# A six-stage perceiver block on one core: last head summed in place, one small copy moved to VectorE, exponentials by 512 keys, expert weights split one stage ahead, result stored in halves

**Trace summary.** How to read it: one execution, slowest core, us unless ns; L and a number is a source line. 1 busy time by engine, 2 the same in 40 slices (tenths; PEclk the granted TensorE clock), 3 DMA queues, 4 the chain that set the end, 5 groups by cost and what they waited for, 6 DMA issues and landing times. The chain is left out here.

```text
span 1499.6 us, 26977 instructions
## 1 busy us (share of the span) xinstructions
PE 1405.1 (94%) x10737; PEld 854.5 (57%) x10737; DVE 1147.4 (77%) x1594; ACT 955.0 (64%) x1754; POOL 108.3 (7%) x99
## 2 busy tenths in 40 slices
PE   2999999999999999999498999999989899998998
PEld 1533333333333333333246899999977764567997
DVE  5999999999999999981456666666667546876665
ACT  1288888888888888889155455545533631775453
POOL 8301111111111011100000000000000000000000
PEclk9999999999999999999799999999999999999999
DMA  7333465554444443317402654545536523102541
GB/s 171 106 47 99 105 159 139 140 136 101 99 111 87 108 86 97 96 30 97 115 0 85 245 205 168 198 180 179 199 126 281 224 92 134 64 1 92 206 185 66
DMA packets 35166, 189.72 MB, mean 127 GB/s; under 512 B 7624, under 2 KB 8048, under 8 KB 23024
## 3 DMA queue, kind: packets, MB, share of 16 engines
q1 hardware_dynamic: 34864, 188.01, 42.0%
q10 hardware_dynamic: 192, 0.20, 0.1%
HBM read 163.50 MB, written 21.54 MB: 123 GB/s over the span
## 5 line engine op out<-in xcount | busy, mean ns | idle before, releaser
L408 DVE TENSOR_REDUCE pm<-bank 128x1 f32<-128x1024 f32 x512 | 621.6, 1223 | 32.1 <-PE bank L484 29.4
L454 ACT ACTIVATE probs<-bank 128x512 f32<-128x512 f32 x1024 | 550.3, 599 | 62.8 <-PE bank L501 2.7
L484 PE MATMUL bank<-kst,qst 50*128 50x512 f32 x1024 | 372.1, 461 | 28.9 <-DMA kst<-kscratch 22.4
L501 PE MATMUL bank<-qst,kst 50*128 50x512 f32 x1024 | 368.6, 448 | 4.0 <-DVE pm L408 0.8
L514 PE MATMUL bank<-probs,vext 128*32 128x256 f32 x3840 | 306.5, 391 | 1.9
L501 PEld LDWEIGHTS bank<-qst,kst 50*128 50x128 f32 x1024 | 151.0, 184 | 215.8 <-ACT probs L454 196.1
L1140 PE MATMUL bank<-e_xhi,e_hi 128*128 128x256 f32 (+1 forms) x784 | 222.1, 283 | 3.0 <-DVE e_lo L1081 2.5
L1140 PE MATMUL bank<-e_xhi,e_lo 128*128 128x256 f32 (+1 forms) x784 | 222.1, 283 | 0.0
L1140 PE MATMUL bank<-e_xlo,e_hi 128*128 128x256 f32 (+1 forms) x784 | 222.1, 283 | 0.0
L514 PEld LDWEIGHTS bank<-probs,vext 128*32 128x32 f32 x3840 | 76.0, 107 | 173.5 <-issue 96.8
L484 PEld LDWEIGHTS bank<-kst,qst 50*128 50x128 f32 x1024 | 148.9, 189 | 44.0 <-DMA kst<-kscratch 22.4
(11 more groups left out here) (204 smaller groups left out, 1512.3 us busy)
## 6 DMA issues: line engine op xcount, KB each, us to landing
raw<-wall SPq DMA_DIRECT2D x34, 1536.0 KB, 6.6
kst<-kscratch SPq DMA_DIRECT2D x192, 128.0 KB, 4.5
raw<-wall SPq DMA_DIRECT2D x10, 2304.0 KB, 8.6
kscratch<-ksplit SPq DMA_DIRECT2D x16, 1024.0 KB, 4.3
kraw<-ctx_rows SPq DMA_DIRECT2D x16, 512.0 KB, 4.0
vraw<-ctx_vt SPq DMA_DIRECT2D x16, 512.0 KB, 4.8
ctxT<-ctxT SPq DMA_DIRECT2D x8, 1024.0 KB, 11.8
nat<-ctx_chunks SPq DMA_DIRECT2D x6, 1024.0 KB, 22.2
```

Of the source, the lines that this page charges most:

```text
L408: nc.vector.tensor_reduce(pm[:, h % 2, r % 4, r // 4:r // 4 + 1], bank[:, 2 * (r % 2):2 * (r % 2) + 2, :], AX.XY, ALU.max).then_inc(pre_re ...
L454: nc.scalar.activation(probs[:, (XT * h + n) % PR, :], bank[:, bank_of(h, n), :], ACT.Exp, scale=XSCALE).then_inc(probs_ready, 1)
L484: ins = nc.tensor.matmul(bank[:, 2 * (r % 2) + j, :], qst[64 * j:64 * j + KR, h, tt * P:tt * P + P], kst[64 * j:64 * j + KR, h % 2, c * 51 ...
L501: nc.tensor.matmul(bank[:, bank_of(h, n), :], kst[64 * j:64 * j + KR, h % 2, m * P:m * P + P], qst[64 * j:64 * j + KR, h, :], start=True, ...
```

**Old kernel.**

| | before |
|---|---|
| median of 3 runs | 1500.22 us (1500.02 to 1500.85) |
| the profiled execution's own time | 1501.39 us |
| its span | 1499.6 us |
| TensorE busy | 1405.1 us (94%) |
| VectorE busy | 1147.4 us (77%) |
| ScalarE busy | 955.0 us (64%) |
| maxima of the first stage (VectorE, L408), 512 of them | 621.6 us |
| exponentials of the first stage (ScalarE, L454), 1024 | 550.3 us |

**Task.**

```python
def xattn0(qkv, y):                       # 16 heads of 16 "channels", 8192 keys each, 512 queries
    q = qkv.reshape(bs * 16, ch, length)
    k = v = y.reshape(bs * 16, ch, -1)
    weight = softmax(einsum('bct,bcs->bts', q * scale, k * scale))
    return einsum('bts,bcs->bct', weight, v).reshape(bs, -1, length)

x = x + xattn0(layernorm(x), ctx)                 # ctx: 4096 x 512
x = x + attn0(layernorm(x), wq, wk, wv, wo)       # 16 heads of 32, rotary, causal
x = x + ffn0(layernorm(x), ...)                   # 32 experts of 256 (6 chosen by sigmoid gate) + shared 512
x = x + xattn1(layernorm(x), ctx, mask)           # softmax(x ctx^T / sqrt(512) | mask) ctx
x = x + attn1(layernorm(x), Wq, bq, ..., Wo, bo)  # 32 heads of 64, 8 for keys and values, biases, causal
x = x + ffn1(layernorm(x), ...)                   # 8 experts of 352 (2 chosen by softmax gate) + shared 704
```

**Change tried.**

- First stage, start: the high part of the first head's keys is stored and loaded before the rest part is there; the second half of the keys is loaded only when the first has landed; ScalarE loads the table of the square root before it waits for the keys; the small operations of the first norm are tensor_scalar instead of tensor_tensor.
- First stage, each head: of the two copies that put the turned maxima beside the queries, ScalarE keeps one and VectorE takes the other.
- First stage, end: heads 8 to 13 are loaded back before the last head's pass ends, and the last head doesn't go through memory: two matmuls with a selection matrix add its four groups.
- Second cross attention: exponentials by 512 keys instead of 1024, in another order with the splits.
- Second self attention: the wait for biases and tables is VectorE's and no longer TensorE's; two half pieces of the first expert unit are split in its last steps.
- Second expert stage: one unit is ready when it begins, and weights are split four units ahead instead of three.
- The result is stored in two halves, each when it is summed, in the last block.

```diff
 def norm_dve:
+    if k == 0:
+        for a in range(TA):
+            ins = nc.vector.tensor_scalar(g.std[:, a, :], g.rstd[:, a, :], g.rstd[:, a, :], None, ALU.mult)
+        link(ins)
...
 def cross_attention_0, SyncE:
+            def load_rows(h, half, rows):
+                row, part = rows
+                keys = kscratch[h, part].rearrange("(c s) n -> c (s n)", c=XC)
+                for j in range(2):
...
-            store_split(0)
-            load_stack(0, 0)
+            sp.wait_ge(split_step, 1)
+            sp.dma_start(kscratch[0, 0], ksplit[:, 0, :].bitcast(F32)).then_inc(first_high_stored, 16)
+            sp.wait_ge(split_step, 2)
+            sp.dma_start(kscratch[0, 1], ksplit[:, 1, :].bitcast(F32)).then_inc(split_stored, 16)
+            sp.wait_ge(first_high_stored, 16)
+            load_rows(0, 0, K_ROWS[0])
+            load_rows(0, 0, K_ROWS[2])
+            sp.wait_ge(split_stored, 16)
+            load_rows(0, 0, K_ROWS[1])
+            sp.wait_ge(stack_lo[0], 192)
             load_stack(0, 1)
...
+                if h == XH - 1:
+                    sp.wait_ge(o_stored[0], 16 * (XH // 2 - 1))
+                    sp.wait_ge(o_stored[1], 16 * (XH // 2 - 1))
+                    for n in range(XHA, XH - 2):
+                        load_nd(n)
...
-            sp.wait_ge(scores, XT * (XH - 1))
-            sp.wait_ge(o_stored[0], 16 * XH // 2)
-            sp.wait_ge(o_stored[1], 16 * (XH // 2 - 1))
-            for h in range(XH - 1):
-                load_nd(h)
-            sp.wait_ge(o_copied, XH)
-            sp.dma_start(oscratch[XH - 1], osb[:, 1, :]).then_inc(o_stored[1], 16)
-            sp.wait_ge(o_stored[1], 16 * XH // 2)
-            load_nd(XH - 1)
+            sp.wait_ge(o_stored[0], 16 * XH // 2)
+            sp.wait_ge(nd_set, 2)
+            load_nd(XH - 2)
+            sp.wait_ge(scores, XT * (XH - 1))
+            for h in range(XHA):
+                load_nd(h)
 VectorE:
+            def stack_negmax(h):
+                dve.wait_ge(negmax_turned, h + 1)
+                nc.vector.tensor_copy(qst[96:98, h, :], bank[96:98, s_bank(h - 1, TURN_AT), :]).then_inc(negmax_stacked, 1)
+
             for h in range(XH):
                 for r in range(XP):
+                    if h >= 1 and r == TURN_UNIT:
+                        stack_negmax(h - 1)
                     dve.wait_ge(pre_scores, XP * h + r + 1)
...
-            for a in range(TA):
-                dve.wait_ge(nd_loaded[a], 16 * XHA)
+            for a in (1, 0):
+                dve.wait_ge(nd_loaded[a], 16 * (XHA - a))
...
+            dve.wait_ge(last_summed, 1)
+            link(nc.vector.reciprocal(last_rden[96:P, :], bank[96:P, 0, :]))
+            dve.wait_ge(last_summed, 2)
+            link(nc.vector.tensor_tensor(last_num[96:P, :], bank[96:P, 1, :], last_rden[96:P, :], ALU.mult))
+            nc.vector.tensor_tensor(X[96:P, 1, :], X[96:P, 1, :], last_num[96:P, :], ALU.add).then_inc(x_final, 1)
 ScalarE:
-                for j in range(2):
-                    rows = slice(64 * j + 32, 64 * j + 34)
-                    nc.scalar.copy(qst[rows, h, :], bank[rows, s_bank(h - 1, TURN_AT), :]).then_inc(negmax_stacked, 1)
+                nc.scalar.copy(qst[32:34, h, :], bank[32:34, s_bank(h - 1, TURN_AT), :]).then_inc(negmax_stacked, 1)
+            act.wait_ge(g.ident_ready, 2)
+            nc.scalar.activation(g.warm[:, :], ident[:, 0:1], ACT.Sqrt)
             act.wait_ge(kraw_loaded[0], 16)
             nc.scalar.copy(ksplit[:, 0, :], kraw[:, 0, :]).then_inc(split_step, 1)
-            norm_act(g, act, 0)
+            act.wait_ge(g.var_ready, 1)
+            nc.scalar.activation(g.std[:, :, :], g.var[:, :, :], ACT.Sqrt).then_inc(g.std_ready, 1)
 TensorE:
+            pe.wait_ge(nd_set, 3)
+            pe.wait_ge(o_copied, XH)
+            for n in (1, 0):
+                nc.tensor.matmul(bank[96:P, 1 - n, :], select[:, n, :], osb[:, 1, :], start=True, stop=True).then_inc(last_summed, 1)
...
 def self_attention (TensorE waits w_loaded, VectorE waits tables_loaded):
-                   lambda q: (q + 7) % 16, 9, [smalls, (bias1_loaded, 16), (qkv1_loaded, 48)],
-                   [(wo1_loaded, 16)], loads_e, later_e)
+                   lambda q: (q + 7) % 16, 9, [(qkv1_loaded, 48)], [smalls, (bias1_loaded, 16)],
+                   [(wo1_loaded, 16)], loads_e, later_e, (rings1, raw1, raw1_loaded, 3, 16, 2))
...
 def experts (arguments AHEAD, DONE), with the store:
-                Rings(g, "e1", I1, (33, 51), (94, 112)), 3, 0, lambda sp: None, None)
+                rings1, 4, 1, lambda sp: None, None, out)
+            if out is not None:
+                for a in range(TA):
+                    sp.wait_ge(x_summed, a + 1)
+                    sp.dma_start(out[a * P:a * P + P], X[:, a, :]).then_inc(out_stored, 16)
...
 def cross_attention_1:
-    MP = 4
+    MP = 8
 ScalarE:
                 if i == 0:
+                    exps(1)
                     cut_high(MC + 1)
-                    exps(1)
-                elif i % 2 and 3 <= i < MI - 1:
-                    cut_high(MC + (i + 1) // 2)
-                if i in (3, 6):
-                    exps(2 + i // 6)
+                elif i % 2:
+                    if i + 3 < 2 * MP:
+                        exps((i + 3) // 2)
+                    if 3 <= i < MI - 1:
+                        cut_high(MC + (i + 1) // 2)
```

More of the change, by code:

```diff
@@ L144, in norm_dve @@
     link(nc.vector.reciprocal(g.rstd[:, :, :], g.std[:, :, :]))
[L146 to L150, removed]
+    if k == 0:
[3 more added lines that the diff above has]
+        for a in range(TA):
+            ins = nc.vector.tensor_scalar(g.std[:, a, :], g.std[:, a, :], -0.5, g.var[:, a, :], ALU.mult, ALU.mult)
+        link(ins)
+        for a in range(TA):
+            ins = nc.vector.tensor_scalar(g.rstd[:, a, :], g.std[:, a, :], 1.5, g.rstd[:, a, :], ALU.add, ALU.mult)
+        link(ins)
+    else:
+        link(nc.vector.tensor_tensor(g.std[:, :, :], g.rstd[:, :, :], g.rstd[:, :, :], ALU.mult))
+        link(nc.vector.scalar_tensor_tensor(out=g.std[:, :, :], in0=g.std[:, :, :], scalar=-0.5, in1=g.var[:, :, :],
+                                            op0=ALU.mult, op1=ALU.mult))
+        link(nc.vector.scalar_tensor_tensor(out=g.rstd[:, :, :], in0=g.std[:, :, :], scalar=1.5, in1=g.rstd[:, :, :],
+                                            op0=ALU.add, op1=ALU.mult))
     for a in range(TA):
@@ L205, in cross_attention_0 @@
     negmax = at(172.25, "negmax", [P, 2, 4])
+    select = at(174.625, "select", [P, 2, 2 * XC])
+    last_num = at(176, "last_num", [P, D])
+    last_rden = at(178, "last_rden", [P, D])
     identr = at(172.5, "identr", [P, P], F32R)
@@ L231, in cross_attention_0 @@
     nd_loaded = [sem("nd_loaded0"), sem("nd_loaded1")]
+    nd_set = sem("nd_set")
+    last_summed = sem("last_summed")
     x_final = sem("x_final")
@@ L261, in store_split @@
                 sp.dma_start(kscratch[h].rearrange("k p n -> p k n"), ksplit[:, :, :].bitcast(F32)).then_inc(split_stored, 16)
+            def load_rows(h, half, rows):
+                row, part = rows
+                keys = kscratch[h, part].rearrange("(c s) n -> c (s n)", c=XC)
+                for j in range(2):
+                    lo = half * XK // 2
+                    sp.dma_start(kst[64 * j + row:64 * j + row + XC, h % 2, lo:lo + XK // 2].bitcast(F32),
+                                 keys[:, j * XK + lo:j * XK + lo + XK // 2]).then_inc([stack_lo, stack_hi][half][h % 2], 16)
             def load_stack(h, half):
@@ L267, in load_stack @@
                     sp.wait_ge(scores, XT * (h - 2) + XT // 2 * (half + 1))
-                for row, part in K_ROWS:
-                    keys = kscratch[h, part].rearrange("(c s) n -> c (s n)", c=XC)
-                    for j in range(2):
-                        lo = half * XK // 2
-                        sp.dma_start(kst[64 * j + row:64 * j + row + XC, h % 2, lo:lo + XK // 2].bitcast(F32),
-                                     keys[:, j * XK + lo:j * XK + lo + XK // 2]).then_inc([stack_lo, stack_hi][half][h % 2], 16)
+                for rows in K_ROWS:
+                    load_rows(h, half, rows)
             def load_q(h):
@@ L411, in _ @@
                 nc.vector.tensor_reduce(negmax[:, h % 2, :], pm[:, h % 2], AX.X, ALU.max, negate=True).then_inc(negmax_ready, 1)
-            for a in range(TA):
-                dve.wait_ge(nd_loaded[a], 16 * XHA)
+            stack_negmax(XH - 1)
+            dve.wait_ge(split_stored, 16 * XH)
+            nc.vector.memset(nd[1][96:P, :, 0, :], 0.0).then_inc(nd_set, 1)
+            nc.vector.memset(nd[1][96:P, :, 1, :], 1.0).then_inc(nd_set, 1)
+            rows = ident[:, :].rearrange("p (e c) -> p c e", e=4)
+            nc.vector.memset(select[:, 0, 0:XC], 0.0)
+            nc.vector.tensor_reduce(select[:, 0, XC:], rows[:, 0:XC, :], AX.X, ALU.add)
+            for n in range(2):
```

(85 more changed lines are left out.)

29 lines of the change are left out of this document (18 added, 11 removed).

**Effect.** Faster: a run takes 1.7% less time than it did.

The changed kernel took 1474.88 us (median of 4 runs, 1473.4 to 1478.31), the kernel before, beside it, 1500.53 us (1500.02 to 1501.38). The ratio is 0.9832 (0.9813 to 0.9851), about 25 us. The prediction was 1473 us with 1466 to 1481 as range, so the time lies in it; not every term of its sum did.

The account below looks back on a forecast made before the run. VectorE was taken to bound the first stage, half the run. Savings of 7.5 + 12.5 + 4 + 1.2 + 1 + 0.8 = 27 us were to turn 1500.2 into about 1473 us, range 1466 to 1481.

Parts of the forecast that it names:

- the end of the first stage: First stage's end: last head's sums by two matmuls in place, so the stage ends near 720.6 instead of 733.2, -12.5 us.
- the other heads would be loaded and summed by then: First stage's end: all heads but the last are already loaded and summed when the last head's sums come; no separate size.
- The copy moved to VectorE: First stage, each head: the copy of about 0.6 us falls mostly into VectorE's first gap; 0.5 us saved, 15 times, -7.5 us.
- the third gap: First stage, per head: VectorE's later stop of 0.31 us around the transposition of the maxima, said to close probably.
- The beginning: First stage's start: earlier high-half store, held-back loads and square root 1.9 us earlier; first matmul near 18.4 us, -4 us.
- the exponentials: Second cross attention: exponentials by 512 shorten TensorE's wait of 3.6 us by 1.2 us.
- The bias wait: Second self attention: taking the bias off TensorE's list saves 1 us.
- The end, from the last sum to the end of the run: Result store at the kernel's end: storing in halves saves 0.8 us.
- The second expert stage: Second expert stage: gains nothing; the norm is the path, and the 2.5 us wait only moves one unit later.
- The strongest way to the other side: First stage: copy closes no gap, +9 us; late loads keep the ending's 19.5 us; 1505 us in all; slower given 0.02.

**Why the total was right, and which terms were not.**

**The main cause, the end of the first stage, was read rightly.** The last head's sums went to memory and back in another layout while TensorE stood still for 19.5 us. Adding them up by two matmuls in place leaves a wait of 0.8 us for the copy, 1.9 us of matmuls and a wait of 4.6 us for VectorE: 7.3 us. The forecast was 12.5 us less; the traces show 12.2 us, and the new ending alone took 10.7 us off the time (ratio 0.9929, 0.9907 to 0.9952), of 25 us in all. The forecast's sum has a slip: 714.3 us and its own terms of 1.2, 3.35 and twice 0.69 us end at 720.2 us and not at 720.6 us; the traces show 6.6 us from the copy's end to the next stage, where it had 6.3 us. That the other heads would be loaded and summed by then was taken for granted, and it is half of the matter: with the last head added in place but all 15 others loaded as late as before, the kernel took 1502.69 us, nothing less (ratio 1.0013). These loads are 3.9 MB at 125 GB/s with a DMA share of 1.01, and the second half of them landed at 719.6 us. The Trainium skill ("SBUF — State Buffer", Door 1: The DMA port swizzle) says that a transfer's rate depends on how many of the 16 ports its partitions reach. Each of these loads goes to 16 partitions, and the rate of 125 GB/s against 430 GB/s for loads to all 128 agrees with that, though no run here changed the partitions.

**The copy moved to VectorE pays, as was forecast, but not in every head.** The claim was that it falls into VectorE's own gaps and saves 0.5 us a head, 15 times, 7.5 us. The copy alone took off 5.6 us (0.9963, 0.995 to 0.9975). In the traces 14 heads went from 40.7 to 40.2 us, and one, the first in which the maxima are turned, went from 38.4 to 39.2 us: VectorE had no gap there, so the copy cost all of its time. That makes 6.8 us. In the other heads the first two gaps closed, 1.0 us, and the copy took 0.70 us; the third gap, of 0.3 us, which was to close "probably", stayed. The rest of the 0.5 us comes from the maxima behind the copy: seven of them take 8.35 us, where seven took 8.61 us before. Which engine sets the 40.2 us that are left is not shown. VectorE is busy for 39.6 us of them and TensorE for 40.0 us, and no run takes the copy off ScalarE without giving it to VectorE.

**The beginning was sized wrongly.** The step that failed was that the square root 1.9 us earlier, with the keys stored and loaded earlier, would let the first matmul start at 18.4 us. It came at 20.3 us (19.9 us with the beginning alone, which took off 2.7 us; 0.9982, 0.9971 to 0.9992). Three things stand behind that in the traces. The square root itself came 1.35 us earlier. The norm now runs beside GpSimd's subtraction, and its last two operations took 1.81 us instead of 1.00 us, so that the queries left 0.5 us earlier and not 1.9 us. And the queries then travel beside the first head's keys, which start 2.7 us earlier than before: their last packet landed at 19.3 us instead of 16.6 us, and the first matmul follows 1.0 us behind it. The keys' last packet landed at 18.6 us, so the keys alone would have missed 18.4 us too. That the keys' loads slow the queries is argued from these times; no run moved the one without the other. On the two operations, the Trainium skill ("SBUF — State Buffer", SBUF: two separate sides) calls the port pair that VectorE and GpSimd share an exclusive lock: of a GpSimd operation and a VectorE operation in a mode that uses both pairs, the one that starts first holds it for its whole instruction, and the other waits. The trace with the beginning alone agrees: GpSimd's subtraction ends at 9.29 us by its record, VectorE's first operation, begun at 8.22 us, took 1.35 us and ended 0.28 us behind it, and the second took 0.53 us.

**A term of 5.9 us was missing.** The prediction passed over the line that says in which step of the loop VectorE subtracts its part of the weights for the experts; the list of changes doesn't name it either. In the first self attention it moved one step later. Before, VectorE waited 2.00 and 1.71 us for ScalarE's rounded piece, ScalarE then 1.58 us each time for VectorE's maxima, and TensorE 0.67 and 1.46 us for the maxima; behind these pauses the granted clock was 0.77 over 15 us, full speed (2.4 GHz) in part and half (1.2 GHz) in part. With this one line changed the stage fell from 77.5 to 71.7 us and the time by 5.9 us (0.9961, 0.9947 to 0.9975). That all changes behind the first stage took off 6.5 us (0.9957, 0.9941 to 0.9973), where the prediction's terms for them make 3 us, is for the most part this line.

**Of the small terms the exponentials look wrong in sign.** In passes of 512 keys the first exponentials are ready sooner: the wait for them fell from 3.6 to 2.75 us, less than the 1.2 us forecast. But in their new order the later ones stand ahead of ScalarE's splits, the rests come late, and TensorE has three new waits of 0.4 us; the steps with such a wait take 3.8 to 3.9 us instead of 3.2 us. From the first transposition of the probabilities to the next stage the traces show 56.6 to 56.9 us in the six kernels with 1024 keys and 59.2 to 59.5 us in the three with 512: 2.6 us lost there for 0.9 us won in front. No run changed the exponentials alone, so this rests on the traces. The bias wait of 1.2 us went, where 1 us was counted. The end, from the last sum to the end of the run, shrank from 3.7 to 2.5 us, 1.2 us where 0.8 us was counted. With the 5.9 us of the line above these make 5.9 + 1.2 + 1.2 - 1.7 = 6.6 us, against the 6.5 us measured for all of them.

**The second expert stage gained nothing, as forecast.** At its start TensorE waits for the norm, 2.6 us before and after the change. The wait of 2.5 us for a rest became one of 2.8 us behind the gate, a unit later. Without the split ahead the kernel took 1473.66 us, ratio 0.9821 against 0.9832.

The four parts add up: 0.71% for the ending, 0.37% for the copy, 0.18% for the beginning and 0.43% for all behind the first stage are 1.69%, and 1.68% was measured; each part is known to 0.1 or 0.2%. That the forecast of 27 us was so near is luck in part. The terms that came out smaller (copy, beginning, exponentials, and the ending by its time) were made up by the one that was missing; without those 5.9 us the kernel would have taken some 1481 us, at the edge of the range. The strongest way to the other side was a copy that closes no gap and loads of the sums that come too late. Neither decided the outcome, but both are real: the copy closes no gap in the first of the 15 heads, and with the loads as late as before the new ending gains nothing.

**What to carry to other kernels.**

When the last piece of a reduction takes a shortcut, ask when the other pieces arrive: the shortcut and the earlier loads took 10.7 us off the time together, and the shortcut alone nothing. An instruction added to a busy engine can pay, if it stands where that engine waits and shortens what it waits for; where the engine has no gap, the instruction costs all of its time. When a load is moved earlier, look at which other loads it then runs beside. Where a condition is rewritten in a general form, put in the values that each caller passes and compare the steps: two engines that hand pieces to each other in a loop need the step between them, and one index moved was worth more than the exponentials, the bias, the store and the expert split together.

**What the runs showed of the hardware that was not expected.**

- The granted clock falls behind pauses of TensorE as short as 0.7 and 1.5 us in a stage that is otherwise busy: 0.77 from 785 to 800 us before, 1.00 in the same stretch once the pauses were gone.
- It also differs between kernels in stretches with the same instructions. From the first self attention's end to the second's start the traces show 417.1 us before and 417.0 to 420.8 us in five kernels that change nothing there. Most of that is the first part of the second cross attention, up to the first transposition of the probabilities: 57.2 us at a mean clock of 0.99 in the kernel before, 58.9 us at 0.96 with the copy alone, 60.5 us at 0.94 with the new ending alone. A single profile settles nothing under 4 us there, and what sets the clock stayed open.
- Loads of 256 KB into 16 partitions moved 125 GB/s with a DMA share of 1.01; the engines count as busy at under a third of the 430 GB/s that full-width loads reach.
- VectorE's two tensor_scalar operations of 512 elements take 1.00 us alone and 1.81 us beside a GpSimd subtraction.
- In the same place a VectorE tensor_tensor of 128x2 took 0.69 us in the kernel before and ended with GpSimd's subtraction; the same operation takes 0.16 us in the next stage's norm, with GpSimd idle.
- The queries' loads, 0.20 MB on a queue of their own, ran from 12.9 to 16.6 us before, and from 12.8 to 19.3 us once the keys' loads on the other queue ran beside them.
